# The second half of the token gather adds onto a position table loaded in its place

## The diff under test

The position table of tiles 8 to 15 is no longer loaded into `pos` but into `h0` itself, by a DMA of its own, with a semaphore `pos_last_in`. The load of tiles 4 to 15 thereby becomes two loads, of tiles 4 to 7 and of tiles 8 to 15. GpSimd waits for that semaphore ahead of the gather of tile 8, and the gathers of tiles 8 to 15 are issued with an addition as the DMA's own operation, so that the token rows are added to what is in `h0`. The VectorE addition of chunks 2 and 3 is dropped, and their statistics wait for the tokens directly. Nothing else in the order of any engine is moved.

```diff
             sp.dma_start(pos[:, 0:CH, :], pos_v[:, 0:CH, :]).then_inc(pos_in, 16)
-            sp.dma_start(pos[:, CH:NT, :], pos_v[:, CH:NT, :]).then_inc(pos_rest_in, 16)
+            sp.dma_start(pos[:, CH:2 * CH, :], pos_v[:, CH:2 * CH, :]).then_inc(pos_rest_in, 16)
+            sp.dma_start(h0[:, 2 * CH:NT, :], pos_v[:, 2 * CH:NT, :]).then_inc(pos_last_in, 16)
...
             for i in range(NT):
+                if i == 2 * CH:
+                    pool.wait_ge(pos_last_in, 16)
                 nc.gpsimd.indirect_dma_start(
                     out=h0[:, i, :], out_offset=None, in_=tok_w,
                     in_offset=bass.IndirectOffsetOnAxis(ap=idx[:, i:i + 1], axis=0),
+                    compute_op=ALU.bypass if i < 2 * CH else ALU.add,
                 ).then_inc(tok_in[i // CH], 16)
...
             def add_position(c):
+                if c >= 2:
+                    return
                 tiles = slice(CH * c, CH * (c + 1))
-                if c <= 1:
-                    dve.wait_ge(pos_rest_in if c else pos_in, 16)
+                dve.wait_ge(pos_rest_in if c else pos_in, 16)
                 dve.wait_ge(tok_in[c], CH * 16)
                 nc.vector.tensor_tensor(h0[:, tiles, :], h0[:, tiles, :], pos[:, tiles, :], ALU.add
                                         ).then_inc(stat_step, 1)
 
             def chunk_stats(c):
-                dve.wait_ge(stat_step, 3 * c + 1)
+                if c <= 1:
+                    dve.wait_ge(stat_step, 3 * c + 1)
+                else:
+                    dve.wait_ge(tok_in[c], CH * 16)
                 for t in range(CH * c, CH * (c + 1)):
                     st = nc.vector.bn_stats(stats1[:, t, :], h0[:, t, :])
```

More of the change, by code:

```diff
@@ L260, in build @@
         ps_f = ps("ps_f", [P, NB_F, 512])
+        pos_last_in = sem("pos_last_in")
         idx_in, pos_in, const_in = sem("idx_in"), sem("pos_in"), sem("const_in")
@@ L921, in chunk_moments @@
             def chunk_moments(c):
-                dve.wait_ge(stat_step, 3 * c + 2)
+                dve.wait_ge(stat_step, 3 * c + 2 - max(c - 1, 0))
                 for t in range(CH * c, CH * (c + 1)):
@@ L928, in chunk_var @@
                 tiles = slice(CH * c, CH * (c + 1))
-                dve.wait_ge(stat_step, 3 * c + 3)
+                dve.wait_ge(stat_step, 3 * c + 3 - max(c - 1, 0))
                 nc.vector.tensor_scalar(var1[:, tiles], mv1[:, tiles, 1], EPS, None, ALU.add).then_inc(var1_ready, 1)
```

## What the kernel has to compute

```python
h = W[x] + pe[None, :, :]                     # x: (1, 2048) ids, W: (50257, 64)
h = h + attention(layernorm(h), Wq, bq, Wk, bk, Wv, bv, beta)
#   attn = Q @ K.T / sqrt(d); bias = sum_n beta[n] * cos(2 pi |i-j| / T_n)
#   softmax(attn + bias) @ V
h = h + ffn(layernorm(h))
#   idx = argmax(x @ router_w.T + router_b)
#   relu(relu(x @ W1[idx] + b1[idx]) @ W2[idx] + b2[idx])
```

## Baseline

| | before |
|---|---|
| time, median of 3 runs | 173.54 us (173.03 to 178.03) |
| time of the profiled execution | 173.86 us |
| span of its profile | 172.0 us |
| PE busy | 147.9 us (86%) |
| DVE busy | 132.8 us (77%) |
| ACT busy | 119.7 us (70%) |
| POOL busy | 63.4 us (37%) |
| gather issues (L382), POOL | 16, 15.8 us busy, from 2.6 us to 23.1 us |
| share of the last-ending chain on L382 | 9% |

### One profiled run, no edit

How to read it: one execution, slowest core, us unless ns; L and a number is a source line. 1 busy time by engine, 2 the same in 40 slices (tenths; PEclk the granted TensorE clock), 3 DMA queues, 4 the chain that set the end, 5 groups by cost and what they waited for, 6 DMA issues and landing times.

```text
span 172.0 us, 3125 instructions
## 1 busy us (share of the span) xinstructions
PE 147.9 (86%) x964; PEld 127.6 (74%) x964; DVE 132.8 (77%) x449; ACT 119.7 (70%) x238; POOL 63.4 (37%) x144
## 2 busy tenths in 40 slices
PE   0262758899779999999999999999999989889894
PEld 0131326686369999999999999899999879767694
DVE  0396487589999999999999999778798746878610
ACT  2014695776759689687696697699879799568240
POOL 5777720066930000560732712772670025300000
PEclk9999999999999999999999999999999999999999
DMA  5811430000000000000000000000000000000001
GB/s 114 163 23 23 93 85 0 0 2 4 0 0 0 0 6 0 2 0 4 0 0 2 0 4 2 0 4 0 2 0 4 31 0 4 0 0 32 2 4 61
DMA packets 2793, 2.88 MB, mean 17 GB/s; under 512 B 1041, under 2 KB 2183, under 8 KB 2760
## 3 DMA queue, kind: packets, MB, share of 16 engines
q1 hardware_dynamic: 1960, 1.66, 3.9%
q0 software_dynamic: 544, 0.78, 2.3%
q10 hardware_dynamic: 272, 0.23, 0.7%
HBM read 2.14 MB, written 0.52 MB: 16 GB/s over the span
## 4 chain that ended last, share of the span: by engine, by line
PE 61%; DVE 10%; POOL 9%; ACT 8%; issue 8%; DMA 2%; DVEq 0%; ACTq 0%
PE ps_t L725 13%; POOL h L382 9%; PE ps_s L710 9%; PE ps_s L711 8%; PE ps_o L738 7%; PE ps_o L740 7%; ACT col_or_prt L556 2%; DVE sc L977 2%; ACT pr L549 2%; DMA h<-in_tok_w,idx 1%; DVE pmax L1038 1%; PE ps_f L825 1%; PE ps_f L754 1%; PE ps_f L826 1%; PE ps_s L816 1%
## 5 line engine op out<-in xcount | busy, mean ns | idle before, releaser
L1049 DVE TENSOR_TENSOR col_or_prt<-ps_t,col_or_prt 128x512 fp32r<-128x512 f32 x64 | 44.0, 688 | 8.3 <-ACT col_or_prt L556 8.2
L556 ACT ACTIVATE col_or_prt<-ps_t 128x512 fp32r<-128x512 f32 x64 | 37.4, 607 | 10.5 <-PE ps_t L725 10.0
L977 DVE CUSTOM_DVE_ANT_0 sc<-ps_s,bias 128x512 f32<-128x512 f32 x64 | 43.1, 680 | 1.5 <-PE ps_s L711 1.4
L725 PE MATMUL ps_t<-ident_rev,pr 128*128 128x128 f32 x256 | 38.5, 273 | 0.0
L549 ACT ACTIVATE pr<-sc,nmax 128x1024 f32<-128x1024 f32 x32 | 37.1, 1160 | 0.0
L738 PE MATMUL ps_o<-col_or_prt,v_split 128*128 128x256 f32 x128 | 34.3, 290 | 0.1
L740 PE MATMUL ps_o<-col_or_prt,v_split 128*128 128x256 f32 x128 | 33.0, 281 | 0.0
L710 PE MATMUL ps_s<-k_hi,q_split 128*128 128x512 f32 x64 | 31.1, 486 | 2.2 <-DVE pmax L977 2.2
L725 PEld LDWEIGHTS ps_t<-ident_rev,pr 128*128 128x128 f32 x256 | 29.9, 142 | 1.5
L738 PEld LDWEIGHTS ps_o<-col_or_prt,v_split 128*128 128x128 f32 x128 | 24.1, 188 | 2.4 <-DVE col_or_prt L1049 0.3
L711 PE MATMUL ps_s<-k_lo,q_split 128*128 128x512 f32 x64 | 25.6, 400 | 0.0
(11 more groups left out here) (207 smaller groups left out, 292.4 us busy)
## 6 DMA issues: line engine op xcount, KB each, us to landing
pos_or_res<-in_c_pos SPq DMA_DIRECT2D x1, 384.0 KB, 5.3
out<-pos_or_res SPq DMA_DIRECT2D x3, 128.0 KB, 1.9
h<-in_tok_w,idx POOLq DMA_INDIRECT x16, 2.5
w_nat<-in_w_d SPq DMA_DIRECT2D x1, 256.0 KB
col_or_prt<-in_c_col POOLq DMA_DIRECT2D x1, 248.0 KB, 5.5
mask_f<-in_c_mask SPq DMA_DIRECT2D x1, 130.0 KB
pos_or_res<-in_c_pos SPq DMA_DIRECT2D x1, 128.0 KB, 4.8
w_s<-in_w_h SPq DMA_DIRECT2D x1, 128.0 KB
```

What stands on the lines that cost most here:

```text
L556: nc.scalar.activation(prt_hi[:, k % 4, :], ps_t[:, k % NB_T, :], ACT.Copy).then_inc(p_hi, 1)
L725: mm = nc.tensor.transpose(ps_t[:, k % NB_T, (2 * b + t) * P:(2 * b + t + 1) * P], pr[:, (2 * m + t) % 4, (2 * q + b) * P:(2 * q + b + 1) ...
L977: nc.vector.tensor_tensor_reduce(sc[:, t % 2, b * 512:(b + 1) * 512], ps_s[:, u % NB_S, :], bias[:, b0:b0 + 512], 1.0, -3.0e38, ALU.add, A ...
L1049: nc.vector.tensor_tensor(prt_lo[:, k % 4, :], ps_t[:, k % NB_T, :], prt_hi[:, k % 4, :].bitcast(F32), ALU.subtract).then_inc(p_lo, 1)
```

## Expected

The gather was taken to bound the kernel, through sixteen GpSimd issues, the last landing and VectorE's fixed order. The sum was 173.54 - 1.05 gained + 0.4 for the adding DMA = 172.9 us, range 172.0 to 175.0.

## On the chip

New time over old: 1.022, so slower.

The kernel after takes 176.72 us (median of 5 runs, 176.50 to 181.16) against 173.23 us before (5 runs). The ratio is 1.022, with a 95% interval of 1.0189 to 1.0251: about 3.5 us slower. The kernel is slower beyond the noise; whether by more than 2% is open, as the interval reaches from under to over 2%. Some executions of most kernels here, the one before included, run for a stretch near the end at half the TensorE clock (granted clock 0.50) and take 4 to 5 us longer: the medians given with a ratio count them, the ratios and the table of all kernels leave them out, and of a profile that shows such a stretch only the first 60 us are read.

What follows compares the result with a forecast made beforehand.

Steps and rivals of the forecast that it cites:

- where the kernel is bound: Sixteen back-to-back gather issues on GpSimd, the last tile's landing at 24.53 us, then VectorE's fixed order bound the kernel.
- the gain: Behind the last landing on VectorE: 0.42 us addition gone, 0.75 us split_k(0) moved mostly into idle time, about 1.05 us less.
- the wait for the table: On GpSimd ahead of tile 8's gather: no visible cost, since that tile is issued only near 13 us.
- the price of the addition in the gather: Adding DMA on tiles 8 to 15: longer landing and perhaps slightly longer issue, estimated at 0.4 us off in all.
- the slower landing: Adding transfer reads its destination before writing, so the landing grows from 2.5 us by some tenths.
- The way to the other side: Eight serial adding issues on GpSimd, 0.3 us more each, 2.4 us in all: 174.9 us; slower by over 2% given 0.07.

## Looking back

### Why the prediction was wrong

The forecast was 172.9 us, a little faster, with a range up to 175.0 us; the kernel takes 176.7 us. It went wrong in one term of its sum, the price of the addition inside the gather, which was taken at 0.4 us for all eight gathers and is about 0.60 us for each.

- **Right: where the kernel is bound.** The path to the end runs through sixteen gather issues back to back on GpSimd, the landing of the last tile, and VectorE's order behind it, up to the instruction that prepares chunk 2 for TensorE's transposes. Across eight kernels this instruction started between 25.45 and 30.35 us, and from its start to the end it was always about 146 to 147 us.
- **Right: the gain.** I expected 1.05 us less between the last landing and that instruction, 0.42 us for the dropped addition and the rest for a piece of K that moves into VectorE's idle time. It was 1.12 us (2.54 us before, 1.42 us after). With the change made in full but all gathers plain, the one run that can be compared took 171.5 us, 1.7 us below the 173.2 us of before. That is more than the gain, and with a single run the rest stays open. The part of the gain that comes from the order is small by itself: with only that piece of K moved ahead of the wait in the kernel before, the time went from 173.2 to 172.8 us, within the noise, and VectorE had no idle time left there.
- **Right: the wait for the table costs nothing.** Ahead of the ninth gather GpSimd pauses 0.30 us, as ahead of every other.
- **Wrong: the price of the addition in the gather, which is the main cause.** I took 0.4 us in all, most of it for a slower landing, "and the issue perhaps by a little". It was the other way round. An adding gather occupies GpSimd for 1.54 us, a plain one for 0.94 us, in the same trace. Eight in series are 8 x 0.60 = 4.8 us, all ahead of the last landing, which moved from 24.53 to 28.93 us (+4.40; the kernel before had 0.6 us of longer plain issues in its profile). Less the gain of 1.12 us that is 3.3 us, and measured are 3.5 us. With four adding gathers, followed by four plain ones, the kernel took 174.4 us, 2.9 us above the one run with all gathers plain, where four times 0.60 us are 2.4 us.
- **Wrong too: the slower landing.** I expected the transfer to take some tenths of a microsecond longer, because it must read its destination first. With the last gather alone adding, the data landed 1.52 us after its issue had ended, as for a plain one. With all eight adding it was 1.60 us, against 1.48 us before. What grew from start to landing, 2.42 to 3.14 us, is nearly all the longer issue.
- **The way to the other side was the right one, at half its size.** I had named eight longer issues in series as the strongest way to a slower kernel, but with 0.3 us each, for 174.9 us. The measured 0.60 us is twice that. The chance of 0.07 was for a kernel slower by over 2%, beyond 177 us; the 174.9 us lay inside the range, and nothing allowed for a price above 0.3 us. No row of the profile before bore on this price, as no gather in it adds; that was the point to give the range more room upward.
- **No sign of contention.** With plain gathers and GpSimd held up by clearing a scratch tile between them, the last landing came 2.93 us later and the time rose 2.9 us, to 174.4 us. Lateness of GpSimd is enough, and from the instruction for TensorE's transposes to the end the kernel after needs 146.3 us, this one with plain gathers 145.9 us, so no cost of the adding traffic beyond the lateness shows there.

The Trainium skill says on its page "Perfetto Trace Analysis", section "DMA Instruction — SWDGE (GPSIMD)", that for a DMA issued by GpSimd the profile's end of the instruction is when the descriptors are written, not when the data have moved. The trace agrees: the last adding gather's instruction ends at 27.33 us (25.79 + 1.54), and its data land at 28.93 us. Read that way the busy time of the gather line is time spent in writing descriptors, which tell the DMA engines what to move, and that was what grew.

The Trainium skill, page "DMA: Bandwidth & Descriptors", section "SWDGE vs HWDGE vs iDMA", ties accumulation during a DMA to GpSimd as the issuing engine. No run here tried another issuer.

### What to carry to other kernels

An operation put into a DMA can cost time on the engine that issues it: here each adding gather held GpSimd for 0.60 us longer. It can pay only where the issuing engine has that time to spare, and this one was the start of the critical chain. Before moving work from one engine to another, ask which of the two ends the waits in that stretch; here 1.1 us was won behind the last landing and 4.4 us lost ahead of it. And when the price of a new form of instruction has no row in the profile and is multiplied by eight in series, the range belongs open on that side.

### What the runs showed of the hardware

The price is mostly for the instruction, not for the rows: 0.60 us more with 128 rows, 0.50 us more with 64. A plain gather of 64 rows (0.91 us) is hardly shorter than one of 128 (0.94 us). What makes up the fixed part stays open. After the issue has ended, the data of an adding gather of 128 rows landed 1.52, 1.60 and 1.67 us later in three kernels, and those of a plain one 1.42 to 1.52 us.

An adding gather moves the same bytes in more packets. The software queue's packets were 544 with none adding, 656 with one, 992 with four and 1440 with eight, which is 112 more for each. With the rows of the last eight gathers halved and four of them adding there were 736, that is 256 fewer than with whole rows, while the extra issue time only fell from 0.60 to 0.50 us; so the packets do not set the length of the issue in proportion. Page lines of the kernel before and of the kernels with one and with four adding:

```profile
q0 software_dynamic: 544, 0.78, 2.3%
```

```profile
q0 software_dynamic: 656, 0.78, 2.3%
```

```profile
q0 software_dynamic: 992, 0.78, 2.7%
```

A stretch of half TensorE clock turned up early in two profiles, that of the kernel after and that of the kernel with plain gathers in which GpSimd clears a scratch tile between them (the filler). Windows of the kernel after: length, busy time of PE, PEld, DVE, ACT and POOL, granted clock, DMA share, GB/s.

```profile
39.00:39.50 0.50, 0.50 (x5) 0.50 (x5) 0.50 (x2) 0.50 (x1) 0.50 (x1) 1.00 0.00 0
39.50:40.00 0.50, 0.50 (x5) 0.50 (x4) 0.50 (x3) 0.50 (x1) 0.44 (x2) 0.61 0.04 16
40.00:40.50 0.50, 0.50 (x3) 0.50 (x3) 0.33 (x2) 0.49 (x3) 0.42 (x2) 0.50 0.00 0
...
42.50:43.00 0.50, 0.50 (x4) 0.40 (x2) 0.08 (x1) 0.39 (x1) 0.45 (x1) 0.50 0.00 0
43.00:43.50 0.50, 0.50 (x7) 0.50 (x6) 0.50 (x1) 0.00 (x0) 0.00 (x0) 0.98 0.00 0
```

The kernel with the filler shows the same 2 us earlier: 0.70 in the window from 37.50 us, 0.50 from 38.00 to 41.00, 0.88 in the next.

For about 3.4 us the granted clock is 0.50, the lower of its two levels, 1.2 GHz. TensorE is busy all the time in it, and had been almost without a gap from 37 us on; from 36 to 37 us it was busy for only 0.31 us. That gap does not explain the stretch: the kernel before has the same gap of 0.31 us busy in 1 us, from 32.5 to 33.5 us, and behind it the granted clock stays at 1.00. What brings the lower clock on stays open.

Both profiled executions have a mean clock of 0.990 and took longer than their siblings: 178.14 against 176.50 to 176.72 us, and 176.17 against 174.08 to 174.76 us. Executions at 0.990 that stand out in the same way are five of the kernel in which only tile 15 adds, one of the kernel in which tiles 8 to 11 add (175.97 us), and one of the kernel before with split_k(0) moved ahead of add_position(3) (174.13 us); they have no profile, so where their slower stretch lies was not seen. The last of these kernels has no adding gather and no late landing, so neither is needed for it. Among the 24 comparable runs of the kernel before in the two groups of experiments there is none at 0.990, so the change may still make it more frequent. The 178.14 us are in the ratio of 1.022. Without it the kernel after is at 176.6 us against 173.2 us, 3.4 us slower, so the stretch is not what makes the loss. These three lower runs have a mean clock of 0.988, and where their slower stretch lies was not seen either. Two runs of before at 0.987 took 172.82 and 173.16 us, no longer than its others.
